# Writing out the remaining engine loops of a sixteen-image hybrid block

## The chip, the core and the metric

The kernel runs on one core of a Trainium2 chip. The core has five engines: TensorE (PE, with its weight loads shown apart as PEld), VectorE (DVE), ScalarE (ACT), GpSimd (POOL) and SyncE (SP, which here issues most DMAs). Each engine has a sequencer of its own that reads that engine's instructions in order, and the engines meet only at semaphores. The metric is the device time of one execution in microseconds (us), as the median of several runs.

## The reference

The input `x` is sixteen images of 56 by 56 pixels with 32 channels. Six residual steps are added to it, one after the other:

```python
x = x + _L0_conv_ref(_gn(x), ...)      # shifted 7x7 window attention, 4 heads
x = x + _L1_conv_ref(_gn(x), ...)      # triangle product: sigmoid gates, bikc,bkjc->bijc, two layer norms
t = _to_tokens(x)
t = t + _L2_attn_ref(_ln_t(t), ...)    # attention over all 3136 tokens of an image
t = t + _L2_ffn_ref(_ln_t(t), ...)     # 8 experts, the best 2 mixed
t = t + _L3_attn_ref(_ln_t(t), ...)    # a state space model, forward and backward
t = t + _L3_ffn_ref(_ln_t(t), ...)     # 8 experts again
```

All of it is float32.

## The kernel before, in words

The images stay in SBUF for the whole program as `X`: 128 partitions hold four images of 32 channels, and there are G = 4 such groups of T = 3136 tokens. A group is worked on in NCH = 7 chunks of CH = 448 columns. The program is a row of 18 phases; each has its own tiles and semaphores, and an all-engine barrier stands between two of them. Inside a phase every engine has a program of its own, written in Python, that runs over groups and chunks and waits on semaphores counted upward.

Most phases have their loops written out by Python: every instruction stands in the program once for each time that it runs, with its addresses and the semaphore values that it waits for as constants. In seven places a hardware loop (`eng.Fori`) is used instead. There the body stands in the program once, the loop's number lives in a register of the sequencer, and what depends on it is computed when it is needed: a slice such as `Xf[:, bass.ds(n * CH, CH)]` takes a register instruction in front of the instruction that uses it (FUSED_REGOPS in the trace), a wait such as `pe.wait_ge(normed, n - 3)` takes an ALU_OP, and each turn of the loop ends in a COMPARE_BRANCH. When a wait stands in front of an instruction with a computed address, it is the register instruction that holds the wait.

The places with such loops are these.

- `phase_ln`, a layer norm over 28 chunks, used four times (ln1 and ln2 with gain and shift, `affine`; ln3 and ln5 without). The first four and the last four chunks are written out already and 20 chunks run in a loop of five turns. Per chunk PE subtracts the mean (L240), ACT squares (L262), PE averages (L244), ACT takes Ln (L266) and Exp (L270), and DVE multiplies; with `affine` that is two instructions, L284 and then L287, which waits for it. The work is staggered: PE's chunk n + 4 waits for DVE's chunk n, and ACT squares a chunk two ahead before it takes Exp.
- `phase_window`, window attention over four groups. Each of PE, ACT and DVE runs a function `group(g, more)` that has 16 steps of scores, softmax and weighing, and then projects out group g and projects in group g + 1. Three groups are turns of a loop and the fourth is written out. POOL's loop has four turns.
- `phase_triangle`, four turns, one a group: gates and sigmoids (L1303, L1310 on PE, L1337, L1342 on ACT), products (L1321, L1362), transposes (L1326 on PE into a ring of three PSUM banks, emptied by L1368 on DVE).
- `phase_triangle_out`, 28 chunks in turns of four: PE multiplies (L1399), DVE gates (L1409), waits for that, and adds to `X` (L1411).
- `phase_attn_prep`, two turns of two groups: DVE splits into half-precision parts, PE and ACT prepare, and SP issues 28 DMAs a group to DRAM (L731, L735, L741).

Global attention itself, both expert phases and the state space model are written out already.

Of the kernel before, what the change touches and what calls it, by code (L numbers as in the profile page):

```python
# [17 lines left out]
G = B // QUAD  # L18
# [167 lines left out]
def phase_ln(nc, name, X, N, PS, const, affine=False, spill=None):  # L186


    DEPTH = 4
    NT = G * NCH  # L190
    with Phase(nc, name) as ph:
# [30 lines left out]
        def chunks(eng, step):  # L222

            for k in range(DEPTH):
                step(k, k)
            with eng.Fori(1, NT // DEPTH - 1) as i:
                for k in range(DEPTH):
                    step(i * DEPTH + k, k)
            for k in range(DEPTH):
                step(NT - DEPTH + k, k)  # L230
# [446 lines left out]
def phase_attn_prep(nc, N, PS, const, keys_d, queries_d, values_d, sigma_d):  # L677
# [6 lines left out]
    with Phase(nc, "prep") as ph:  # L684
# [29 lines left out]

        def by_two(eng, body):

            with eng.Fori(0, G // 2) as i:
                for u in range(2):
                    body(i * 2 + u, u)

# [67 lines left out]
        @block.vector  # L788
        def _(dve):
            dve.wait_ge(pe_step, 1)  # L790
            link = Link(dve, dve_step)
            link(dve.tensor_scalar(raw[:, :], PS[:, 0, 0:P], 1.0 / C, None, ALU.mult))
            link(dve.tensor_reduce(most[:, :], raw[:, :], AX.X, ALU.max, apply_absolute_value=True))
            dve.wait_ge(pe_step, 2)
            link(dve.tensor_reduce(top[:, :], PS[0:1, 1, 0:P], AX.X, ALU.max))
            dve.wait_ge(pe_step, 3)
            link(dve.tensor_scalar(sigma[:, :], PS[:, 2, 0:1], 1e-20, None, ALU.max))
            link(dve.reciprocal(inv[:, :], sigma[:, :]))

            dve.memset(vt[:, :, :, :, :].rearrange("p u q k c -> p (u q k) c")[:, :, C - 1:C], 1.0).then_inc(values_cleared, 1)  # L800
            dve.wait_ge(values_cleared, 1)
            dve.memset(vt[T - (KT - 1) * P:P].rearrange("p u q k c -> p (u q) k c")[:, :, KT - 1, C - 1:C], 0.0).then_inc(values_cleared, 1)
            dve.memset(NG[:, T:TPAD], 0.0).then_inc(values_cleared, 1)
            for u in range(2):
                dve.memset(token[:, u:u + 1], 0.0).then_inc(stored[u], 1)
            dve.tensor_scalar(scaled[:, :], raw[:, :], inv[:, 0:1], None, ALU.mult).then_inc(matrix_ready, 1)

            def split_group(i, u):
                g = i * 2 + u
                dve.wait_ge(stored[u], i * STORED + 1)  # L810

                dve.tensor_copy(NG[:, 0:T], N[:, bass.ds(g, 1), :].rearrange("p o t -> p (o t)")).then_inc(group_copied, 1)
                dve.wait_ge(group_copied, g + 1)
                dve.tensor_copy(nh[u][:, :], NG[:, 0:T]).then_inc(split, 1)
                dve.wait_ge(split, 2 * g + 1)
                dve.tensor_tensor(nl[u][:, :], NG[:, 0:T], nh[u][:, :], ALU.subtract).then_inc(split, 1)
                for c in range(NCH):
                    cols = slice(c * CH, (c + 1) * CH)
                    dve.wait_ge(query_ready, g * NCH + c + 1)
                    dve.tensor_copy(yh[u][:, cols], PS[:, c % 2, 0:CH]).then_inc(query_high, 1)  # L820
                    dve.wait_ge(query_high, g * NCH + c + 1)
                    dve.tensor_tensor(yl[u][:, cols], PS[:, c % 2, 0:CH], yh[u][:, cols], ALU.subtract).then_inc(query_split, 1)

            with dve.Fori(0, G // 2) as i:
                for u in range(2):
                    split_group(i, u)

# [422 lines left out]
def phase_triangle(nc, N, PS, const, gate_d):  # L1250
# [11 lines left out]
    with Phase(nc, "tri") as ph:  # L1262
# [21 lines left out]
        @block.sync  # L1284
        def _(sp):
            sp.dma_start(cst[:, :], const).then_inc(const_loaded, 16)
            with sp.Fori(0, G) as g:
                sp.wait_ge(sigmoid_ready, g * SIG + NCH)
                sp.dma_start(gate_d[:, bass.ds(g, 1), :].rearrange("p o t -> p (o t)"), gate).then_inc(gate_stored, 16)
            sp.wait_ge(gate_stored, 16 * G)  # L1290

        @block.tensor
        def _(pe):
            pe.wait_ge(const_loaded, 16)
            with pe.Fori(0, G) as g:
                pe.wait_ge(group_copied, g + 1)
                zk = ZG[:, :].rearrange("p (k j) -> p j k", j=IMG)
                for n in range(SIG):
                    if n >= SBANKS:
                        pe.wait_ge(sigmoid_ready, g * SIG + n - SBANKS + 1)  # L1300
                    bank = n % SBANKS
                    if n < NCH:
                        mm = pe.matmul(PS[:, bank, 0:CH], cst[:, at["wg"]], ZG[:, n * CH:(n + 1) * CH], start=True, stop=True)  # L1303
                    else:
                        for r in range(R4):
                            for h in range(HALVES):
                                i = ((n - NCH) * HALVES + h) * R4 + r
                                w = cst[:, at["wa"]] if i < IMG else cst[:, at["wb"]]
                                src = ZG[:, i * IMG:(i + 1) * IMG] if i < IMG else zk[:, i - IMG, :]
                                mm = pe.matmul(PS[half(h), bank, r * P:(r + 1) * P], src, w, start=True, stop=True)  # L1310
                    mm.then_inc(pre_ready, 1)
                pe.wait_ge(sigmoid_ready, g * SIG + SIG)
                for n in range(MOV):
                    if n >= VBANKS:
                        pe.wait_ge(moved, g * MOV + n - VBANKS + 1)
                    bank = SBANKS + n % VBANKS
                    for r in range(R8 if n < PRODUCTS else R4):
                        if n < PRODUCTS:
                            for h in range(HALVES):
                                ch = (n * HALVES + h) * R8 + r  # L1320
                                mm = pe.matmul(PS[half(h), bank, r * IMG:(r + 1) * IMG], a_k[:, :, ch], b_k[:, :, ch], start=True, stop=True)  # L1321
                        else:
                            if n == PRODUCTS and r == 0:
                                pe.wait_ge(moved, g * MOV + PRODUCTS)
                            j = (n - PRODUCTS) * R4 + r
                            mm = pe.transpose(PS[:, bank, r * P:(r + 1) * P], p_i[:, j, :], cst[:, at["ident"]])  # L1326
                    mm.then_inc(moved_ready, 1)

        @block.scalar
        def _(act):  # L1330
            act.wait_ge(zeroed, 3)
            with act.Fori(0, G) as g:
                for n in range(SIG):
                    act.wait_ge(pre_ready, g * SIG + n + 1)
                    bank = n % SBANKS
                    if n < NCH:
                        last = act.activation(gate[:, n * CH:(n + 1) * CH], PS[:, bank, 0:CH], ACT.Sigmoid)  # L1337
                    else:
                        for h in range(HALVES):
                            i = ((n - NCH) * HALVES + h) * R4  # L1340
                            out = a_k[0:IMG, i:i + R4, :] if i < IMG else b_k[0:IMG, i - IMG:i - IMG + R4, :]
                            last = act.activation(out, PS[half(h), bank, :].rearrange("k (i c) -> k i c", i=R4), ACT.Sigmoid)  # L1342
                    last.then_inc(sigmoid_ready, 1)

        @block.vector
        def _(dve):
            for a in (a_k, b_k):
                dve.memset(a[:, :, :], 0.0).then_inc(zeroed, 1)
            dve.memset(shared[:, :], 0.0).then_inc(zeroed, 1)
            with dve.Fori(0, G) as g:  # L1350
                def group(a):
                    return a[:, bass.ds(g, 1), :].rearrange("p o t -> p (o t)")

# [17 lines left out]
def phase_triangle_out(nc, X, N, PS, wf, gate_d):  # L1371

    with Phase(nc, "tri_out") as ph:
# [10 lines left out]
        NT, RING = G * NCH, 4  # L1384
# [7 lines left out]
        def _(pe):  # L1392
            pe.wait_ge(const_loaded, 16)
            for n in range(RING):
                pe.matmul(PS[:, n, 0:CH], cst[:, :], Nf[:, n * CH:(n + 1) * CH], start=True, stop=True).then_inc(ready, 1)
            with pe.Fori(1, NT // RING) as i:
                for k in range(RING):
                    pe.wait_ge(gated, i * RING + k - RING + 1)
                    pe.matmul(PS[:, k, 0:CH], cst[:, :], Nf[:, bass.ds((i * RING + k) * CH, CH)], start=True, stop=True).then_inc(ready, 1)  # L1399
# [1 line left out]
        @block.vector  # L1401
        def _(dve):
            dve.wait_ge(gate_loaded, 16)
            with dve.Fori(0, NT // RING) as i:
                for k in range(RING):
                    n = i * RING + k
                    cols = bass.ds(n * CH, CH)
# [43 lines left out]
def phase_window(nc, X, PS, norm, const):  # L1451
# [16 lines left out]
    with Phase(nc, "win") as ph:  # L1468
# [49 lines left out]
        def _(pe):  # L1518
# [94 lines left out]
            pe.wait_ge(const_ready, 1)  # L1613
            for c in range(NCH):
                project(0, c)
            with pe.Fori(0, G - 1) as g:
                group(g, True)
            group(G - 1, False)

# [1 line left out]
        def _(act):  # L1621
# [33 lines left out]
            act.preload_act_table_set(LN_EXP)  # L1655
            act.wait_ge(const_ready, 1)
            keep(0)
            with act.Fori(0, G - 1) as g:
                group(g, True)
            group(G - 1, False)  # L1660

        @block.gpsimd
        def _(pool):
            with pool.Fori(0, G) as g:
                for s in range(GROUPS):
                    pool.wait_ge(inv_ready, g * GROUPS + s + 1)
                    e = probs[0:USED, s % DEEP, :, 0:WT]
# [3 lines left out]
        def _(dve):  # L1671
# [86 lines left out]
            normed(0)  # L1758
            for c in range(0, NCH, 2):
                keep(0, c)  # L1760
            with dve.Fori(0, G - 1) as g:
                group(g, True)
            group(G - 1, False)

# [1050 lines left out]
```

## Time and profile before

| what | value |
|---|---|
| median of three runs | 5801.15 us (5791.68 to 5807.18) |
| profiled execution | 5802.97 us, its span 5801.2 us, mean granted clock 0.922 |
| PE busy | 4889.6 us (84% of the span), 43569 matmuls |
| DVE busy | 4334.7 us (75%), 7002 instructions |
| ACT busy | 2949.2 us (51%), 4614 instructions |
| POOL busy | 343.3 us (6%), 162 instructions |
| instruction loads | q8: 334 packets, 5.47 MB; q14: 124 packets, 1.02 MB |

The span runs from the first to the last instruction of the profiled execution, and 1.8 us lie around it. Busy time counts what the engine itself does; what its sequencer does (register instructions, branches, waits) is not counted. Because phases stand one behind the other with a barrier between, a phase's time is changed only by what ends last inside it.

### The profile page before, as it was taken

How to read it: one execution, taken by the hardware profiler on the slowest of the kernel's cores; microseconds unless marked ns; L12 is line 12 of the kernel's file. 1: busy time of each engine (PE TensorE's matmuls, PEld its weight loads, DVE VectorE, ACT ScalarE, POOL GpSimd, SP SyncE). 2: the span in 40 equal slices, each digit the busy share in tenths (PEclk: the TensorE clock that was granted, in tenths of full speed). 3: DMA queues.
4: the chain of work that ended last, by engine and by line, in shares of the span. 5: the costliest groups of instructions: out<-in, count | busy, mean ns of one | idle time of the engine just before them, and what ended most of it. 6: DMA issues, size and time to landing. Idle time of an engine off the chain costs nothing. (4 is left out here: it accounts for less than half of the span.)

```text
span 5801.2 us, 106293 instructions
## 1 busy us (share of the span) xinstructions
PE 4889.6 (84%) x43569; PEld 2162.7 (37%) x43569; DVE 4334.7 (75%) x7002; ACT 2949.2 (51%) x4614; POOL 343.3 (6%) x162
## 2 busy tenths in 40 slices
PE   3767757773999999999999996877999999999677
PEld 2454444631233332333333221323444444444323
DVE  7887785454888887888888771685888888888477
ACT  1233325351176666666666664315666666666220
POOL 0222220000000000000000002000000000000100
PEclk7878888997699999999999998888999999999879
DMA  1000000017000000000000102442111111110545
GB/s 52 2 2 2 2 2 24 23 46 190 15 12 15 15 15 24 20 15 15 15 15 15 29 7 60 117 107 81 41 35 29 41 35 29 41 35 18 127 114 134
DMA packets 92458, 234.56 MB, mean 40 GB/s; under 512 B 36736, under 2 KB 69504, under 8 KB 84608
## 3 DMA queue, kind: packets, MB, share of 16 engines
q1 hardware_dynamic: 91088, 221.38, 15.3%
q10 hardware_dynamic: 912, 6.69, 0.5%
q8 instruction: 334, 5.47, 0.4%
q14 instruction: 124, 1.02, 0.1%
HBM read 147.39 MB, written 80.41 MB: 39 GB/s over the span
## 5 line engine op out<-in xcount | busy, mean ns | idle before, releaser
L1050 DVE TENSOR_REDUCE attn_block_max<-PS 128x1 f32<-128x448 f32 x2800 | 1549.3, 617 | 325.6 <-PE PS L952 321.3
L1036 ACT ACTIVATE attn_probs<-PS,attn_sigma 128x896 f32<-128x896 f32 (+1 forms) x1456 | 1347.3, 975 | 635.9 <-PE PS L983 635.8
L952 PE MATMUL PS<-attn_keys,attn_queries 96*128 96x448 f16 x2800 | 1011.0, 368 | 76.4 <-DMA attn_queries<-queries_d 63.1
L983 PE MATMUL PS<-attn_queries,attn_keys 98*128 98x448 f16 x2800 | 952.6, 355 | 27.9 <-ACT attn_probs L1036 24.1
L997 PE MATMUL PS<-attn_probs,attn_values 128*32 128x448 f32 x5600 | 750.3, 552 | 2.3 <-ACT attn_probs L1036 2.3
L952 PEld LDWEIGHTS PS<-attn_keys,attn_queries 96*128 96x128 f16 x2800 | 272.9, 97 | 909.4 <-DVE attn_block_max L1050 710.9
L2426 DVE TENSOR_TENSOR mamba_mix<-mamba_ex,mamba_gs 128x896 f32<-128x896 f32 x448 | 486.2, 1085 | 18.0 <-DVE mamba_xs L2405 10.6
L2209 ACT ACTIVATE mamba_ex<-PS 128x448 f32<-128x448 f32 x896 | 438.0, 541 | 113.2 <-PE PS L2060 112.0
L983 PEld LDWEIGHTS PS<-attn_queries,attn_keys 98*128 98x128 f16 x2800 | 260.0, 98 | 260.7 <-ACT attn_probs L1036 128.5
L2072 PE MATMUL PS<-mamba_mix,mamba_xe 128*32 128x112 f32 x7168 | 269.5, 264 | 50.2 <-DVE mamba_mix L2426 45.4
L640 DVE TENSOR_TENSOR ffn_xe<-ffn_rep,PS 128x896 f32<-128x896 f32 x224 | 240.0, 1084 | 61.9 <-PE PS L427 57.7
L1549 PE MATMUL PS<-win_const,win_probs 128*128 128x128 f32 x1024 | 172.3, 315 | 124.8 <-DVE win_attn_t L1701 116.8
L2060 PE MATMUL PS<-mamba_mov,mamba_stat 128*128 128x448 bf16 x896 | 248.2, 359 | 0.0
L2072 PEld LDWEIGHTS PS<-mamba_mix,mamba_xe 128*32 128x32 f32 x7168 | 171.9, 109 | 172.3 <-issue 103.6
L997 PEld LDWEIGHTS PS<-attn_probs,attn_values 128*32 128x32 f32 x5600 | 121.3, 108 | 288.0 <-issue 261.9
L1668 POOL TENSOR_TENSOR win_probs<-win_probs,win_inv 113x1568 f32<-113x1568 f32 x64 | 182.9, 2857 | 631.8 <-DVE win_inv L1746 631.8
L427 PE MATMUL PS<-ffn_gate_t,ffn_sel 96*128 96x448 bf16 x448 | 136.9, 401 | 80.4 <-DVE ffn_xe L640 74.4
L1651 ACT ACTIVATE win_ot<-PS 128x196 f32<-128x196 f32 x64 | 21.3, 333 | 335.3 <-PE PS L1562 335.3
L1549 PEld LDWEIGHTS PS<-win_const,win_probs 128*128 128x128 f32 x1024 | 128.7, 159 | 161.2 <-DVE win_attn_t L1701 147.0
L1701 DVE TENSOR_TENSOR win_attn_t<-PS,win_rel_mask 128x512 f32<-128x512 f32 x256 | 164.4, 673 | 28.8 <-PE PS L1549 28.5
L1070 DVE COPY attn_result<-PS 33x448 f32<-33x448 f32 x112 | 69.1, 617 | 148.9 <-PE PS L964 140.5
L1182 POOL MEMSET attn_add_row<- 32x3136 f32 x4 | 10.8, 2704 | 2750.1 <-POOLq L50 2749.9
(301 smaller groups left out, 7168.9 us busy)
## 6 DMA issues: line engine op xcount, KB each, us to landing
ffn_rep<-tokens_d SPq DMA_DIRECT2D x224, 224.0 KB, 4.5
mamba_taps<-tokens_d SPq DMA_DIRECT2D x64, 392.0 KB, 6.9
tokens_d<-N SPq DMA_DIRECT2D x12, 1568.0 KB, 5.1
out_d<-mamba_out SPq DMA_DIRECT2D x32, 392.0 KB
mamba_add_val<-out_d SPq DMA_DIRECT2D x16, 784.0 KB, 34.4
attn_keys<-keys_d SPq DMA_DIRECT2D x16, 588.0 KB, 5.3
attn_queries<-queries_d SPq DMA_DIRECT2D x16, 588.0 KB, 7.2
sums_d<-attn_result SPq DMA_DIRECT2D x16, 404.2 KB
```

What stands on the lines that cost most here:

```text
L640: dve.tensor_tensor(xe[:, k % 2, q], rep[:, k % REPS, q:q + 1, :].to_broadcast([P, SIDES, CH]), PS[:, bank:bank + SIDES, 0:CH], ALU.mult). ...
L952: pe.matmul(ring_bank(n)[:, 0:CH], queries[u][0:PARTS, n // NCH * P:(n // NCH + 1) * P], keys[u][0:PARTS, n % NCH * CH:(n % NCH + 1) * CH] ...
L983: mm = pe.matmul(PS[:, 2 * ((s + u) % 2) + k % 2, 0:CH], keys[u][:, k * P:(k + 1) * P], queries[u][:, s // PAIRS * CH:(s // PAIRS + 1) * C ...
L997: mm = pe.matmul(PS[side, SUMS_BANK, 0:CH], values[u][:, k, :], probs[:, (c + u) % 2, k // 2 % 4, k % 2, :], start=(k < SIDE), stop=(k >= ...
L1036: act.activation(probs[:, (c + u) % 2, p % 4, 0:n, :], PS[:, bank:bank + n, 0:CH], ACT.Exp, scale=sigma[:, 0:1]).then_inc(probs_ready, 1)
L1050: dve.tensor_reduce(block_max[:, n // NCH, n % NCH:n % NCH + 1], ring_bank(n)[:, 0:CH], AX.X, ALU.max).then_inc(ring_used, 1)
L1549: mm = pe.transpose(PS[:, 4 + q % 2, n * P:(n + 1) * P], probs[:, s % DEEP, lanes:lanes + 2, :].rearrange("p h m -> p (h m)"), cst[:, at[" ...
L1668: pool.tensor_tensor(e, e, inv[0:USED, s % 2, :].unsqueeze(2).to_broadcast([USED, LANES, WT]), ALU.mult).then_inc(probs_ready, 1)
L2060: pe.matmul(PS[:, 5 + d, 0:CH], stat[:, s, d, r, :], mov[:, s, d, r, :], start=True, stop=True).then_inc(S["e_ready"], 1)
L2072: mm = pe.matmul(PS[C * g:C * g + C, 7, r * CHUNK:(r + 1) * CHUNK], xe[:, s, lanes:lanes + C], mix[:, r % 2, d, h, :], start=odd == 0, sto ...
L2209: act.activation(ex[:, r % 2, d].rearrange("p h l -> p (h l)"), PS[:, 5 + d, 0:CH], ACT.Exp).then_inc(S["exp_ready"], 1)
L2426: dve.tensor_tensor(mix[:, r % 2], ex[:, r % 2], g, ALU.mult).then_inc(S["mix_done"], 1)
```

## The change: what it does

Every `Fori` becomes a Python `for` with the same range, so that each body stands in the program once a turn, with constant addresses and constant semaphore values. Order, tiles, semaphores and work stay as they are. The diff, cut to one hunk of each kind (PE, ACT, DVE, SP and POOL have the same edit at 14 places in all):

```diff
@@ phase_ln @@
-            with eng.Fori(1, NT // DEPTH - 1) as i:
+            for i in range(1, NT // DEPTH - 1):
                 for k in range(DEPTH):
                     step(i * DEPTH + k, k)
@@ phase_attn_prep (by_two, for SP, PE and ACT; split_group for DVE) @@
-            with eng.Fori(0, G // 2) as i:
+            for i in range(0, G // 2):
@@ phase_triangle (SP, PE, ACT, DVE) @@
-            with pe.Fori(0, G) as g:
+            for g in range(0, G):
@@ phase_triangle_out (PE; DVE likewise from 0) @@
-            with pe.Fori(1, NT // RING) as i:
+            for i in range(1, NT // RING):
@@ phase_window (PE, ACT, DVE; POOL over all G) @@
-            with pe.Fori(0, G - 1) as g:
+            for g in range(0, G - 1):
                 group(g, True)
             group(G - 1, False)
```

## Rows read from the trace of the kernel before

**Rows 1.** Stages: stretch, length; busy PE, PEld, DVE, ACT, POOL; clock; DMA share, GB/s.

```profile
64.27:836.92 772.65, 522.35 (x8488) 356.66 (x8488) 621.21 (x802) 232.90 (x489) 182.86 (x64) 0.83 0.01 3
...
918.22:1150.57 232.35, 171.32 (x2200) 150.72 (x2200) 110.48 (x127) 86.64 (x144) 0.00 (x0) 0.89 0.07 29
...
1313.12:1437.21 124.09, 48.55 (x161) 25.21 (x161) 62.66 (x79) 14.49 (x28) 0.00 (x0) 0.73 0.84 211
```

**Rows 2.** PE's branches, by line: ns min/median/max, first and last start.

```profile
L1616 PEldq COMPARE_BRANCH  x3: 83/3735/3750, 302.0 to 680.1; - x3
...
L226 PEldq COMPARE_BRANCH  x20: 76/210/233, 880.9 to 3951.3; - x20
```

**Rows 3.** Timeline at the window's first turn and its last: start, us, what, idle.

```profile
300.95 0.88 DVE L1731 TENSOR_TENSOR X<-PS,X 128x196 f32 x6
306.06 0.94 PEld L1527 LDWEIGHTS PS<-win_km,win_qt 32*49 32x49 f32 x32 [6.89 <-issue]
...
679.11 0.88 DVE L1731 TENSOR_TENSOR X<-PS,X 128x196 f32 x6
...
680.34 0.96 PEld L1527 LDWEIGHTS PS<-win_km,win_qt 32*49 32x49 f32 x32 [3.00 <-issue]
```

**Rows 4.** First and last softmax maximum of window groups 1, 2, 3.

```profile
L1739 DVE TENSOR_REDUCE win_top<-PS x16: 1728/1781/1792, 307.8 to 429.6; 113x32 f32<-113x1568 f32 x16
...
L1739 DVE TENSOR_REDUCE win_top<-PS x16: 1728/1781/1791, 498.3 to 617.0; 113x32 f32<-113x1568 f32 x16
...
L1739 DVE TENSOR_REDUCE win_top<-PS x16: 1728/1781/1793, 682.0 to 801.1; 113x32 f32<-113x1568 f32 x16
```

**Rows 5.** Timeline of ln1: a chunk written out, then one in the loop.

```profile
870.92 0.68 DVE L284 SCALAR_TENSOR_TENSOR ln_rstd<-PS,ln_const,ln_rstd 128x448 f32<-128x448 f32 x1 [7.97 <-ACT ln_rstd L270]
...
871.64 0.45 DVE L287 TENSOR_SCALAR N<-ln_rstd,ln_const 128x448 f32<-128x448 f32 x1
...
872.15 0.30 PEld L240 LDWEIGHTS PS<-N,ln_const 128*128 128x128 f32 x2 [0.86 <-DVE N L287]
...
884.73 0.68 DVE L284 SCALAR_TENSOR_TENSOR ln_rstd<-PS,ln_const,ln_rstd 128x448 f32<-128x448 f32 x1 [0.74 <-ACT ln_rstd L270]
...
885.56 0.45 DVE L287 TENSOR_SCALAR N<-ln_rstd,ln_const 128x448 f32 x1
...
886.16 0.30 PEld L240 LDWEIGHTS PS<-N,ln_const 128*128 128x128 f32 x2 [0.97 <-issue]
```

**Rows 6.** ACT's Exp: looped ln1, looped ln3, expert phase's written-out norm.

```profile
L270 ACT ACTIVATE ln_rstd<-ln_sq x16: 567/568/569, 877.1 to 903.3; 128x448 f32<-128x448 f32 x16
...
L270 ACT ACTIVATE ln_rstd<-ln_sq x19: 567/568/568, 1277.6 to 1304.7; 128x448 f32<-128x448 f32 x19
...
L531 ACT ACTIVATE ffn_rstd<-ffn_sq x9: 567/568/568, 3628.3 to 3640.3; 128x448 f32<-128x448 f32 x9
```

**Rows 7.** Timeline of DVE in triangle's output, one chunk in the loop.

```profile
1246.65 0.62 DVE L1409 TENSOR_TENSOR tri_out_mix<-PS,tri_out_gate 128x448 f32<-128x448 f32 x1
1247.39 0.63 DVE L1411 TENSOR_TENSOR X<-X,tri_out_mix 128x448 f32 x1
...
1247.93 0.62 DVE L1409 TENSOR_TENSOR tri_out_mix<-PS,tri_out_gate 128x448 f32<-128x448 f32 x1
```

**Rows 8.** Timeline of the triangle: DVE's transposes of one group.

```profile
1092.24 6.91 DVE L1368 TENSOR_SCALAR N<-PS 128x224 f32 x14 [0.75 <-PE PS L1326]
```

**Rows 9.** Preparation: SP's register instruction, then stretches with the columns of Rows 1.

```profile
L731 SPq MOVE keys_d<-prep_nh x32: 29/29/38, 1327.8 to 1417.3; - x32
...
1340.00:1350.00 10.00, 8.73 (x30) 4.49 (x29) 9.11 (x11) 3.08 (x7) 0.00 (x0) 0.87 0.99 286
...
1410.00:1420.00 10.00, 0.00 (x0) 0.00 (x0) 0.00 (x0) 0.00 (x0) 0.00 (x0) 0.50 0.99 221
```

**Rows 10.** The page: busy time by engine, and instruction loads (packets, MB, share).

```profile
PE 4889.6 (84%) x43569; PEld 2162.7 (37%) x43569; DVE 4334.7 (75%) x7002; ACT 2949.2 (51%) x4614; POOL 343.3 (6%) x162
...
q8 instruction: 334, 5.47, 0.4%
```

More of the change, by code:

```diff
@@ L822, in split_group @@
                     dve.tensor_tensor(yl[u][:, cols], PS[:, c % 2, 0:CH], yh[u][:, cols], ALU.subtract).then_inc(query_split, 1)
-            with dve.Fori(0, G // 2) as i:
+            for i in range(0, G // 2):
                 for u in range(2):
@@ L1286, in _ @@
             sp.dma_start(cst[:, :], const).then_inc(const_loaded, 16)
-            with sp.Fori(0, G) as g:
+            for g in range(0, G):
                 sp.wait_ge(sigmoid_ready, g * SIG + NCH)
@@ L1294, in _ @@
             pe.wait_ge(const_loaded, 16)
-            with pe.Fori(0, G) as g:
+            for g in range(0, G):
                 pe.wait_ge(group_copied, g + 1)
@@ L1331, in _ @@
             act.wait_ge(zeroed, 3)
-            with act.Fori(0, G) as g:
+            for g in range(0, G):
                 for n in range(SIG):
@@ L1349, in _ @@
             dve.memset(shared[:, :], 0.0).then_inc(zeroed, 1)
-            with dve.Fori(0, G) as g:
+            for g in range(0, G):
                 def group(a):
@@ L1403, in _ @@
             dve.wait_ge(gate_loaded, 16)
-            with dve.Fori(0, NT // RING) as i:
+            for i in range(0, NT // RING):
                 for k in range(RING):
@@ L1657, in _ @@
             keep(0)
-            with act.Fori(0, G - 1) as g:
+            for g in range(0, G - 1):
                 group(g, True)
@@ L1663, in _ @@
         def _(pool):
-            with pool.Fori(0, G) as g:
+            for g in range(0, G):
                 for s in range(GROUPS):
@@ L1760, in _ @@
                 keep(0, c)
-            with dve.Fori(0, G - 1) as g:
+            for g in range(0, G - 1):
                 group(g, True)
```

## The prediction, written before the changed kernel ran

> **What bounds the kernel now.** I read the busy times by stage first, because a barrier stands between any two phases and only what ends last inside a phase counts. The reader should see that the touched phases are a small part of the span: the window takes 772.65 us, the triangle 232.35, the preparation 124.09 [rows 1], and the four layer norms and the triangle's output are shorter still. Everything else, global attention and the state space model above all, is written out already and stays. In the window no engine is busy all the time (DVE 621 of 773 us); in the preparation the DMA share is 0.84, against 0.01 and 0.07 in the other two [rows 1]. Next I looked at the turns of the loops: who stands still, and for how long. Last I looked for places where the same work runs once from a loop and once written out, because there the price of the loop can be read straight off: the window's last group against the ones before, the first chunks of a layer norm against its loop, and the norm inside the expert phase against ln3.
>
> **The change part by part.** What goes away is of three kinds: the branch, the register instruction in front of a computed address, and the ALU instruction in front of a computed wait value.
>
> *The window's turn.* PE's two taken branches at L1616 take 3.74 us, against 0.21 us in the short loop of the layer norm; the third, not taken, takes 83 ns [rows 2]. Is it on the path? DVE's last addition ends at 300.95 + 0.88 = 301.83, and PE's next weight load starts at 306.06, 4.23 us later. At the last turn the same step goes from 679.11 + 0.88 = 679.99 to 680.34, which is 0.35 us [rows 3]. DVE, ACT and POOL all wait for these scores, so nothing covers it. Each of two turns gives 4.23 - 0.35 = 3.88 us, and the 83 ns branch with a little register work at all three gives some 0.3 us more. Together 8.1 us.
>
> *The window's steps.* Fifteen step intervals take 121.8 us in group 1 and 118.7 in group 2, both looped, and 119.1 in group 3, written out [rows 4]. The written-out one lies between the looped ones, so addresses and waits cost nothing here: DVE's sequencer runs them while DVE computes. I take 0. The bounds are a loss of 0.4 and a gain of 2.7 us a group, by the two pairs.
>
> *The affine layer norms, ln1 and ln2.* This is a circle of waits, so delays in it count. Exp of chunk m releases L284 and L287 on DVE, L287 releases PE's chunk m + 4, ACT squares that, and only then takes Exp of m + 2. Written out, L287 starts 871.64 - 870.92 - 0.68 = 0.04 us after L284 ends; in the loop it is 885.56 - 884.73 - 0.68 = 0.15. PE starts 872.15 - 871.64 - 0.45 = 0.06 us after L287 written out, and 886.16 - 885.56 - 0.45 = 0.15 in the loop [rows 5]. The wait there sits on the register instruction, whose own time comes after the semaphore. So a round of two chunks loses 0.11 + 0.09 = 0.20 us. The looped pace is (903.3 - 877.1)/15 = 1.75 us a chunk, or 3.50 a round [rows 6]; ACT's own floor, read off next, is 3.0 a round, so 3.30 is still above it and the whole 0.20 comes through. Ten rounds a phase make 2.0 us, two phases 4.0. PE's own 0.21 us branch lies inside PE's waiting time.
>
> *The plain layer norms, ln3 and ln5.* The loop runs at (1304.7 - 1277.6)/18 = 1.51 us a chunk and the written-out norm of the expert phase at (3640.3 - 3628.3)/8 = 1.50 [rows 6]. ACT's three instructions set that pace in both. I take 0; if that cover were gone the cost would be the 0.09 us a round of above, 0.9 us a phase.
>
> *Triangle's output.* DVE goes from L1409 to L1411, which needs its result. The gap is 1247.39 - 1246.65 - 0.62 = 0.12 us [rows 7], against 0.04 for the same kind of pair written out [rows 5]. The next L1409 starts 0.09 us before L1411 ends, so its register work is hidden already. DVE's pace is 1247.93 - 1246.65 = 1.28 us and DVE sets the end of the phase once its gate has landed: 28 times 0.08 is 2.2 us.
>
> *The triangle.* Sigmoids run back to back on ACT and products on PE, so nothing comes from there; the turn itself hides behind DVE's copy of the next group. What is left is the transposes: 14 of L1368 in 6.91 us, in a ring of three banks where PE waits for DVE and DVE for PE [rows 8]. L1368 writes to a computed address, so its wait sits on a register instruction too, and I take the 0.10 us of the layer norm's two gaps [rows 5]. It counts once in three instructions, some 4.3 times a group, four groups: 1.7 us. The bounds are 0, if DVE's own pace is the limit, and 14 x 4 x 0.10 = 5.6, if every one of them counts.
>
> *The preparation.* SP issues 112 DMAs, each with register work such as a MOVE of 29 ns in front, from 1327.8 us on [rows 9]. But the DMA share is 0.99 both while DVE still works and in the tail when no engine does [rows 9], so SP waits for the DMAs and its own work lies under theirs. I take 0. If that cover were gone, what can be won is the time in which the DMAs stand idle: 16% of 124.09 us is 19.9 [rows 1], of which 1327.8 - 1313.1 = 14.7 lie before the first store [rows 9], which leaves 5.2 us as the upper bound.
>
> *What is added.* Longer programs have to be brought in. The triangle's loop runs 2200/4 = 550 matmuls and as many weight loads a group [rows 1], which makes 3 x 1100 new instructions. Today 43569 matmuls and as many loads run, and all but 3300 repeats of them came in as 334 packets, or 5.47 MB [rows 10]: some 250 instructions a packet, so about 13 packets more. The window's body, 8488/4 x 2 = 4244 instructions [rows 1], already needs some 17 packets a group, and the written-out group shows no loss for it [rows 4]. I take 0, with the bounds under the rivals.
>
> The sum is 8.1 + 4.0 + 2.2 + 1.7 = 16.0 us. The profiled execution's span of 5801.2 becomes 5785.2, its time of 5802.97 becomes 5787.0. That execution lies 1.8 us above the median of the runs shown, so against the median the forecast is 5801.15 - 16.0 = 5785.1 us.
>
> **The rivals.**
>
> *The pause at the window's turn stays.* If the 3.74 us were the price of bringing in the code of the next group, and not of jumping to it, a program without jumps would pay it too. For it speaks that the short loops' branches cost only 0.21 us [rows 2]. Against it speaks the last turn, where the code behind is new as well and PE goes on after 0.35 us [rows 3]. Then 7.8 us are missing: 5792.9. The Trainium skill, page "Advanced Engine Details and Errata", section "Control Flow Timing", gives about 108 ns for a compare-and-branch; by that figure three turns would give an estimated 0.3 us and the total would be close to this rival's. The trace does not agree with it: 0.21 us in the short loop and 3.74 in the window [rows 2].
>
> *SP's issue sets the preparation.* Then 5.2 us more come: 5779.9. The DMA share of 0.99 speaks against it.
>
> *Written-out code stalls PE: slower.* The place is the triangle, whose body stays on the engine between turns today. If each of its 13 new packets stopped PE as the window's turn does, for 3.74 us, that is 49 us on top of -16.0, so 5834; from five packets on (18.7 us) the change is a loss. Against it speak 17 packets in window group 3 without a loss [rows 4], and the expert norm at the pace of a loop [rows 6].
>
> *The clock shifts.* Groups 1 and 2 have the same code and differ by 3.1 us [rows 4], at a mean granted clock of 0.83 in this stage [rows 1], between the levels of 1.2 and 2.4 GHz. With everything behind the first turn shifted, three later window groups may come out 3.1 us better or worse: up to 9 us either way, 5776 to 5794.
>
> **How the numbers follow.** The forecast, a gain of 12 to 21 us, has 0.55; the pause that stays 0.10; SP's issue 0.08; stalls 0.09; the clock 0.18, half each way. The runs of one kernel spread from 5791.68 to 5807.18, so 0.3% (17.4 us, below 5783.7) is about what can be told from no change. The forecast lies just inside it. Of its 0.55 I put 0.23 beyond 17.4 us, for the 2.7 us of a window group and the triangle's bound are gains that I left out; with SP's issue and the better half of the clock, faster gets 0.40. Slower is 0.08, nearly all of the stalls, and the same is left with 0.52. The range takes in the clock both ways with the upper bounds of preparation and transposes below, and the pause that stays with a worse clock above: 5770 to 5799.
>
> **What would show it.** Right: no branch at the window's turn and PE back within 0.4 us; ln1 and ln2 some 2 us shorter with 0.04 and 0.06 us in the two gaps; a pace of 1.20 us in the triangle's output; ln3, ln5 and the preparation unchanged within 1 us; more instruction packets and no gap at them. Wrong: a pause of microseconds on PE where nothing is waited for, a preparation that ends much sooner or later, or window groups whose steps differ by more than the 3.1 us.

## The result, and the profile after

| | before | after |
|---|---|---|
| median of 20 runs each | 5802.28 us (5788.76 to 5810.82) | 5787.8 us (5778.73 to 5798.53) |
| span of the profiled execution | 5801.2 us | 5787.8 us |

The ratio is 0.9975, with a 95% interval of 0.9969 to 0.9981: 14.5 us less, 0.25%, clear of the noise, though less than the 0.3% that the prediction took for the least that can be told from no change. The forecast was 16.0 us less. The phases as the two profiles have them:

| phase (us) | before | after | difference |
|---|---|---|---|
| window | 772.65 | 766.30 | -6.35 |
| ln1, ln2 | 55.71, 56.92 | 54.75, 52.28 | -0.96, -4.64 |
| triangle | 232.35 | 235.50 | +3.15 |
| triangle's output | 55.04 | 53.52 | -1.52 |
| ln3, ln5 | 50.59, 56.34 | 50.20, 58.15 | -0.39, +1.81 |
| preparation | 124.09 | 121.99 | -2.10 |

Stages, as in [rows 1] (length; busy PE, PEld, DVE, ACT, POOL; clock; DMA share, GB/s). Work is the same; the triangle's clock fell from 0.89 to 0.85.

```profile
64.35:830.65 766.30, 516.70 (x8488) 352.43 (x8488) 621.60 (x802) 232.94 (x489) 182.81 (x64) 0.85 0.01 3
910.65:1146.15 235.50, 174.39 (x2200) 153.83 (x2200) 109.07 (x127) 82.82 (x141) 0.00 (x0) 0.85 0.08 30
1302.14:1424.13 121.99, 51.74 (x161) 28.52 (x161) 62.59 (x79) 14.69 (x28) 0.00 (x0) 0.68 0.86 214
```

No branch is left at L1616 or L226 [rows 2]. The window's first and last turn, as in [rows 3]: PE's weight load now starts 303.41 - 302.48 - 0.87 = 0.06 us after DVE's last addition, and 0.05 at the last turn, where it was 4.23 and 0.35. The gain is 2 x 4.17 + 0.3 = 8.64 us.

```profile
302.48 0.87 DVE L1731 TENSOR_TENSOR X<-PS,X 128x196 f32<-128x196 f32 x6
303.41 0.60 PEld L1527 LDWEIGHTS PS<-win_km,win_qt 32*49 32x49 f32 x32 [2.71 <-DVE X L1731]
...
671.96 0.88 DVE L1731 TENSOR_TENSOR X<-PS,X 128x196 f32<-128x196 f32 x6
672.89 0.94 PEld L1527 LDWEIGHTS PS<-win_km,win_qt 32*49 32x49 f32 x32 [2.71 <-DVE X L1731]
```

The softmax maxima of groups 1 to 3, as in [rows 4]: 121.7, 120.4 and 120.4 us for fifteen steps, where it was 121.8, 118.7 and 119.1. Group 3 was written out in both kernels and differs by 1.3 us, so this is no effect of the loops.

```profile
L1739 DVE TENSOR_REDUCE win_top<-PS x16: 1726/1782/1792, 304.7 to 426.4; 113x32 f32<-113x1568 f32 x16
...
L1739 DVE TENSOR_REDUCE win_top<-PS x16: 1728/1782/1792, 490.3 to 610.7; 113x32 f32<-113x1568 f32 x16
...
L1739 DVE TENSOR_REDUCE win_top<-PS x16: 1728/1782/1792, 674.6 to 795.0; 113x32 f32<-113x1568 f32 x16
```

One chunk of ln1 where the loop was, as in [rows 5]: L287 starts 880.89 - 880.18 - 0.68 = 0.03 us after L284 ends (0.15 in the loop), PE 881.40 - 880.89 - 0.45 = 0.06 after L287 (0.15). Exp as in [rows 6]: sixteen of ln1 take 24.8 us between first and last, 1.65 a chunk instead of 1.75.

```profile
880.18 0.68 DVE L284 SCALAR_TENSOR_TENSOR ln_rstd<-PS,ln_const,ln_rstd 128x448 f32<-128x448 f32 x1 [0.33 <-ACT ln_rstd L270]
...
880.89 0.45 DVE L287 TENSOR_SCALAR N<-ln_rstd,ln_const 128x448 f32<-128x448 f32 x1
...
881.40 0.30 PEld L240 LDWEIGHTS PS<-N,ln_const 128*128 128x128 f32 x2 [0.46 <-DVE N L287]
...
L270 ACT ACTIVATE ln_rstd<-ln_sq x16: 567/568/568, 871.4 to 896.2; 128x448 f32<-128x448 f32 x16
```

Triangle's output, DVE, as in [rows 7]: the pace is 1237.13 - 1235.94 = 1.19 us instead of 1.28. From its first to its last gating DVE takes 32.24 us instead of 34.66; 1.1 us of that went back because the gate landed later: the first gating starts 19.65 us into the phase instead of 18.56.

```profile
1235.94 0.62 DVE L1409 TENSOR_TENSOR tri_out_mix<-PS,tri_out_gate 128x448 f32<-128x448 f32 x1
1236.59 0.63 DVE L1411 TENSOR_TENSOR X<-X,tri_out_mix 128x448 f32<-128x448 f32 x1
1237.13 0.62 DVE L1409 TENSOR_TENSOR tri_out_mix<-PS,tri_out_gate 128x448 f32<-128x448 f32 x1
```

The triangle's transposes in the second group, as in [rows 8]: 6.38 us instead of 6.91.

```profile
1033.34 6.38 DVE L1368 TENSOR_SCALAR N<-PS 128x224 f32<-128x224 f32 x14 [0.81 <-PE PS L1326]
```

SP's first DMA issues of the preparation, which had the register instructions of [rows 9] in front of them: of before, then of after (start, us). The second issue of before takes 3.10 us. An instruction packet of 16 KB is under way there, from 0.23 us before the first issue on, for 3.51 us; after has none.

```profile
1327.82 0.36 SPq L731 DMA_DIRECT2D keys_d<-prep_nh  x1
1328.37 3.10 SPq L731 DMA_DIRECT2D keys_d<-prep_nl  x1
1331.65 1.10 SPq L731 DMA_DIRECT2D keys_d<-prep_nh  x2
```

```profile
1316.78 0.34 SPq L731 DMA_DIRECT2D keys_d<-prep_nh  x1
1317.16 0.42 SPq L731 DMA_DIRECT2D keys_d<-prep_nl  x1
1317.63 1.28 SPq L731 DMA_DIRECT2D keys_d<-prep_nh  x2
```

Busy time and instruction loads, as in [rows 10]: 11 packets more.

```profile
PE 4888.7 (84%) x43569; PEld 2168.9 (37%) x43569; DVE 4334.8 (75%) x7002; ACT 2947.4 (51%) x4611; POOL 343.2 (6%) x162
...
q8 instruction: 345, 5.65, 0.4%
```

### The profile page after: what moved, and what is told of

Its sections match the earlier page's. It is cut to its first block and busy times, and to the rows that moved or that the text cites. A ratio compares the mean times of both kernels' runs of the same rounds, so it can differ in the third digit from the quotient of the medians.

```text
span 5787.8 us, 103928 instructions
## 1 busy us (share of the span) xinstructions
PE 4888.7 (84%) x43569; PEld 2168.9 (37%) x43569; DVE 4334.8 (75%) x7002; ACT 2947.4 (51%) x4611; POOL 343.2 (6%) x162
## 5 line engine op out<-in xcount | busy, mean ns | idle before, releaser
L2426 DVE TENSOR_TENSOR mamba_mix<-mamba_ex,mamba_gs 128x896 f32<-128x896 f32 x448 | 486.6, 1086 | 18.4 <-DVE mamba_xs L2405 10.6
L997 PEld LDWEIGHTS PS<-attn_probs,attn_values 128*32 128x32 f32 x5600 | 121.3, 108 | 287.6 <-issue 261.6
```

The costliest lines, as they stand in the source:

```text
L997: mm = pe.matmul(PS[side, SUMS_BANK, 0:CH], values[u][:, k, :], probs[:, (c + u) % 2, k // 2 % 4, k % 2, :], start=(k < SIDE), stop=(k >= ...
L2426: dve.tensor_tensor(mix[:, r % 2], ex[:, r % 2], g, ALU.mult).then_inc(S["mix_done"], 1)
```

## The experiments

Ratios are against runs of the kernel before on the same chip, with the 95% interval.

**The window's turn.** First its four loops alone, then PE's alone:

```diff
-            with pe.Fori(0, G - 1) as g:      # L1616; window_only: ACT, DVE and POOL too
+            for g in range(0, G - 1):
```

> The kernel before with the four loops of the window alone written out (PE, ACT, DVE and POOL), every other loop kept. Theory (the branch of PE at the window's turn is what the change removes): each of the two turns goes from 4.23 us between DVE's last addition and PE's next weight load to at most 0.35 us, the window's stretch becomes some 8 us shorter than 772.65 us, less or more by up to 3 us where its granted clock differs, and the total lies near 5802.3 - 8 = 5794 us. Every other phase keeps its length within the 1 us in which unchanged code is seen to vary, the triangle within 4 us (clock). Rival (the pause is the price of code that is new to the engine, however it is reached): PE pauses by some 3.7 us at the same two places, and the total stays at 5802 us. Rival (addresses and waits in the steps count too): the fifteen steps of a group become shorter by 1 us or more at an equal clock, and the total falls below 5790 us.

> The kernel before with one loop of the window written out, that of PE (its matmuls and weight loads); ACT, DVE and POOL keep their loops, and so do all other phases. Theory: only PE's branch of 3.74 us is on the path, those of ACT and DVE take 0.04 to 0.07 us; so this one line brings the whole 8 us of the window, about 5794 us. Rival (the turn is paid by whichever engine jumps, or by all four jumping at once): DVE or ACT now hold the turn up, and less than 4 us come.

Measured: 5785.8 us, 0.9974 (0.9961 to 0.9988), and 5792.0 us, 0.9984 (0.9975 to 0.9993). In both PE is back 0.05 or 0.06 us after DVE's last addition at every turn. The first turn with PE's loop alone written out, 298.29 - 297.36 - 0.88 = 0.05 us:

```profile
297.36 0.88 DVE L1731 TENSOR_TENSOR X<-PS,X 128x196 f32 x6
298.29 0.54 PEld L1527 LDWEIGHTS PS<-win_km,win_qt 32*49 32x49 f32 x32 [2.71 <-DVE X L1731]
```

So PE's loop alone causes the pause, and by the totals 9 us (interval 4 to 14.5) of the 14.5 hang on that one line. The first total is some 8 us lower than I expected, which lies at the edge of its interval; the intervals of the two runs overlap. The steps are no shorter (120.96, 120.41, 119.24 us). Over all profiles the window takes 771 to 778 us with PE's branch (5 kernels) and 756 to 766 without (9), on average 12 us apart, more than the 8.64 of the turns. Of the rest, 2.3 us on average stand between a group's last maximum and its last addition: this takes 61.5 to 63.1 us, but 57.6 to 58.7 in 6 of 27 turns without the branch and in 1 of 15 with it. The granted clock tells them apart: it is 0.86 to 0.90 in these seven stretches and 0.78 to 0.83 in the others. The steps of all four groups make up another 1.2 (482.5 us against 481.3), well inside their spread from kernel to kernel, 475 to 487. Why some turns get the better clock is not shown.

Why is this branch dear and those of the other loops not? In the triangle I gave PE's loop a longer body, each instruction issued two or four times (so the same values are written again):

```diff
-  mm = pe.matmul(...)          # all four places of phase_triangle
+  for _ in range(2):           # 4 in triangle_x4
+      mm = pe.matmul(...)
```

> The kernel before with every PE instruction of the triangle's loop issued four times (the same values are written again): 2200 matmuls and as many weight loads a group instead of 550, so that the body of PE's loop is as long as the window's, 2122 of each. Nothing else differs; the triangle becomes much longer. Read from it is only PE's branch back at L1295, 0.21 us in the kernel before. Theory (the price of the branch follows the length of the body that it jumps back over): 3 to 4 us, as at the window's turn. Rival (what makes the window's branch dear is something else in that phase): 0.2 us.

> The kernel before with every PE instruction of the triangle's loop issued twice (the same values are written again), a body of 1100 matmuls and as many weight loads. With 550 the branch back took 0.21 us, with 2200 it took 3.3 to 3.9 us. If the price grows with the length, it is about 1.3 us here; if it is one step, paid by every body that is too long to stay with the engine, it is either 0.2 or 3.3 to 3.9 us.

The branch back at L1295 (ns min/median/max), with two and then with four times the body:

```profile
L1295 PEldq COMPARE_BRANCH  x4: 83/3551/3878, 1027.3 to 1294.6; - x4
```

```profile
L1295 PEldq COMPARE_BRANCH  x4: 83/3512/3850, 1121.3 to 1670.3; - x4
```

0.21 us with 1100 instructions, 3.3 to 3.9 with 2200 and with 4400: one step, and no growth behind it. The Trainium skill, page "Runtime: NRT & Kernel Launch", section "Instruction fetch mechanics", gives PE an instruction memory of 2048 instructions and says that a taken branch whose target is not in the "current 2-page window" waits for a fetch. The step between 1100 and 2200 agrees with the 2048; a branch back over 1100, which is more than two pages of 256, did not wait.

**Everything but the window.**

```diff
 # the changed kernel with the four Fori of phase_window put back
```

> The changed kernel with the four loops of the window put back; layer norms, triangle, triangle's output and preparation stay written out. Theory: the window keeps its two branches of 3.7 us and a length near 772.65 us; ln1 and ln2 gain 2.0 us each between their first and last L287, triangle's output 2.2 us, the triangle's transposes 0.4 us a group, so the total is about 8 us below the kernel before, near 5794 us. Together with the run that writes out the window alone it makes up the whole of the 14.5 us. Rival (the window's gain is the whole of it): 5802 us. On the preparation: the changed kernel was 2.1 us shorter there, where one DMA issue of SP took 3.1 us in the kernel before, beside an instruction packet. If that was an accident of that execution, this run and the other one show issues below 1.3 us whichever way the preparation is written; if the loop's code causes it, it is there in the runs with the loop and absent here.

Measured: 5800.7 us, 0.9992 (0.9983 to 1.0001). PE's branches are back (3.98 and 3.60 us). ln1 and ln2 take 43.67 and 43.68 us from the first to the last L287, as expected, triangle's output 32.24; the triangle, though, 236.87 us. The total gained 4.6 us by the ratio, 1.0 by the medians, instead of 8; its interval, from no gain to 9.9 us, holds both my 8 and the rival's 0, so the terms stand on the readings inside the phases and not on this total. On the preparation: its issues stay at or below 1.42 us here and at or below 1.27 in the next run, which keeps SP's loop, so the 3.1 us issue is not the loop's.

**One engine at a time.** To see which wait costs what:

```diff
-            chunks(pe, step)                      # phase_ln, PE
+            chunks(pe, step, name == "ln2")       # True: written out
-            chunks(dve, step)                     # phase_ln, DVE
+            chunks(dve, step, name == "ln1")
 # and DVE's loops of phase_triangle and phase_triangle_out written out
```

> The kernel before with one engine written out in each of four phases, so that each is read by itself: ln1 with DVE's loop alone, ln2 with PE's loop alone, the triangle and its output with DVE's loops alone. The window keeps its loops. Theory (a wait value that is computed in a register costs about 0.1 us after the semaphore, on each engine in the circle): from the first to the last L287, ln1 goes from 45.70 to about 44.6 us (ten rounds by 0.11), ln2 from 45.69 to about 44.8 us (ten by 0.09); triangle's output gets its whole gain, a pace of 1.20 us instead of 1.28 and 2.2 us; the triangle's fourteen transposes at the full clock take 6.4 us instead of 6.9. The total is about 5802.3 - 1.1 - 0.9 - 2.2 - 2 = 5796 us, with the triangle's clock good for 3 us either way. Rival (it is PE's side alone that counts in the layer norm): ln1 45.7 and ln2 43.7 us. Rival (PE's waits set the transposes): they stay at 6.9 us.

Measured: 5799.0 us, 0.9992 (0.9983 to 1.0001). L287 (line 291 here) in ln1 and ln2, from first to last 44.60 and 44.78 us:

```profile
L291 DVE TENSOR_SCALAR N<-ln_rstd,ln_const x28: 452/453/454, 877.6 to 922.2; 128x448 f32<-128x448 f32 x28
...
L291 DVE TENSOR_SCALAR N<-ln_rstd,ln_const x28: 452/453/455, 1167.7 to 1212.5; 128x448 f32 x20, 128x448 f32<-128x448 f32 x8
```

Both terms hold by themselves: 0.11 us a round on DVE, 0.09 on PE. Triangle's output gets its whole 2.4 us from DVE, and so do the transposes:

```profile
1098.28 6.40 DVE L1372 TENSOR_SCALAR N<-PS 128x224 f32<-128x224 f32 x14 [0.75 <-PE PS L1330]
```

**The circle cut.** If a circle of waits sets the pace of these norms, cutting it elsewhere must pay too:

```diff
-                    pe.wait_ge(normed, n - DEPTH + 1)
+                    pe.wait_ge(scaled if affine else normed, n - DEPTH + 1)
...
+                if affine and n >= DEPTH:
+                    act.wait_ge(normed, n - DEPTH + 1)
                 act.wait_ge(log_ready, n + 1)
```

> The changed kernel with the circle of ln1 and ln2 cut shorter: PE's centring matmul of a later chunk waits for L284, which is the last to read the bank, and not for L287, which follows 0.04 us later and takes 0.45 us; ACT's Exp waits for L287 of four chunks before instead, since it writes what L287 reads. Theory (the circle of waits sets the pace of these norms, as the prediction's 0.20 us a round has it): a round of two chunks, 3.32 us in the changed kernel, falls by up to 0.49 us and is then held by ACT at 3.0 us; from the first to the last L287 it takes 39.9 to 40.5 us instead of 43.67, in both norms, and the total is about 7 us below the changed kernel. Rival (DVE's or ACT's own work sets the pace): 43.7 us, no change; the added waits of ACT could cost 0.1 us a chunk, 2.8 us a norm.

Measured: 5780.0 us, 0.9962 (0.9948 to 0.9975). From first to last L287 (line 289 here) 39.88 and 39.89 us, the 39.85 of the plain norm ln3. So the circle did set the pace, and moving one wait in it (with one added on ACT) was worth 7.6 us in the two norms.

```profile
L289 DVE TENSOR_SCALAR N<-ln_rstd,ln_const x28: 452/453/456, 860.5 to 900.3; 128x448 f32<-128x448 f32 x28
...
L289 DVE TENSOR_SCALAR N<-ln_rstd,ln_const x28: 453/454/455, 1147.8 to 1187.7; 128x448 f32<-128x448 f32 x28
```

What holds the norms now is PE, and not ACT as the expectation had it. PE's four passes of a chunk (L240 and L244, two each) start 0.376 us apart without a gap, as its passes do in a gate stage of the triangle at the full clock (below), and 4 x 0.376 = 1.50 us is the pace of a chunk: 872.69 - 871.19. ACT's square (L262) starts 0.04 us after PE's L240 ends in every chunk of the four norms, so ACT waits for PE there. The plain norms have the same spacing, in the kernel before too.

```profile
871.19 0.91 PE L240 MATMUL PS<-N,ln_const 128*128 128x448 f32 x2
...
871.94 0.92 PE L244 MATMUL PS<-ln_sq,ln_const 128*128 128x448 f32 x2
...
872.14 0.54 ACT L262 ACTIVATE ln_sq<-PS 128x448 f32<-128x448 f32 x1
...
872.69 0.92 PE L240 MATMUL PS<-N,ln_const 128*128 128x448 f32 x2
```

**The triangle.** It became 3 us longer, and every run with DVE written out has it at 235.5 us or more, against 230 to 233 in the kernels that keep all of its loops at their old length (three). What differs is PE's gate stage: 5.53 us where all its matmuls run at the full clock (the higher of the two levels, 2.4 GHz), else 6.9 to 8.5. The four gate stages took 25.69 us before and 28.72 after. Third group, of before and of after (ns of one, min/median/max):

```profile
L1303 PE MATMUL PS<-tri_ZG,tri_const x14: 539/539/643, 1049.8 to 1054.8; 128*128 128x448 f32 x14
```

```profile
L1303 PE MATMUL PS<-tri_ZG,tri_const x14: 539/539/1112, 1041.4 to 1047.9; 128*128 128x448 f32 x14
```

Four runs, each the changed kernel with one edit:

```diff
 # triangle_dve_loop:
-            for g in range(0, G):
+            with dve.Fori(0, G) as g:
 # triangle_delay, ahead of the copy into ZG:
+                dve.memset(pad[:, :], 0.0).then_inc(padded, 1)        # 512 columns
 # transposes_slowed and transposes_graded, ahead of L1368:
+                        dve.memset(pad[...], 0.0).then_inc(padded, 1) # 1 column; 96, 150, 200, 96
```

> The changed kernel with one loop put back, that of DVE in the triangle. In the runs so far the triangle takes 229.9 to 232.7 us where DVE loops and 235.5 to 236.9 us where it is written out, though each group's transposes are 0.5 us faster written out: PE's gate stage (L1303) takes 5.5 us in most groups of the one and 7.1 to 7.2 us in nearly all groups of the other. Theory (the written-out DVE changes where PE's granted clock falls, and that costs more than the transposes give): with the loop back the triangle takes 230 to 233 us, its transposes 6.9 us again, its gate stage 5.5 us in two groups or more, and the total is 3 to 5 us below the changed kernel. Rival (an accident of where the phase starts): the triangle stays at 235 us or above, and the total is the changed kernel's or 2 us more.

> The changed kernel with one more DVE instruction per triangle group, a clear of 512 columns of a tile that nobody reads, in front of the copy that starts the group: about 0.5 us of waiting in each of four groups, some 2 us of work more. It tells apart why PE's gate stage runs at the lower clock in the written-out triangle. Theory one (the place of the stage in time: a group of 51.05 us meets the full clock each time, one that is half a microsecond shorter drifts off it): the delay restores the old length of a group, gate stages of 5.5 us come back while the transposes keep 6.4 us, and the triangle takes 230 to 233 us, faster by 3 us in spite of more work. Theory two (PE's denser transposes themselves bring the lower clock after them): the gate stages stay at 7.1 to 7.2 us and the triangle takes 237.5 us, 2 us more than the changed kernel.

> The changed kernel with each of DVE's transposes in the triangle (L1368) held back by one tiny clear in front of it, 128x1, about 0.06 us; PE's transposes, which wait for their banks, become less dense, as they were beside DVE's loop. So far PE's gate stage took 5.5 us in 8 of 16 groups with DVE's loop and in 0 of 20 groups without it, also where a delay was put in front of the group. Theory (dense transposes bring the lower clock into what follows): the transposes take 6.7 to 7.3 us at the full clock, gate stages of 5.5 us come back in one of the last three groups or more, and the triangle takes 230 to 235 us, below the changed kernel's 235.5 though every transpose is slower. Rival (it has to do with the loop and not with the pace of the transposes): no gate stage of 5.5 us, and the triangle takes 236 to 239 us.

> The changed kernel with a wider clear in front of each of DVE's transposes in the triangle, 96, 150, 200 and 96 columns in the four groups (some 0.1 to 0.2 us by the clear of 7168 columns, 6.03 us). With a clear of one column the transposes had become faster, 6.03 us instead of 6.4, so that run did not slow them. So far, behind a group whose transposes ran wholly at the full clock, PE's next gate stage took 5.5 us in 9 of 10 groups with DVE's loop (transposes 6.9 us) and in 0 of 8 groups without it (6.0 to 6.4 us). Theory (dense transposes bring the lower clock into the next gate stage): here the transposes take 6.9 us or more at the full clock, and the gate stage behind such a group takes 5.5 us, so that a group comes down to 51 to 52 us although the written-out code stays. Rival (it has to do with the loop, not with the pace of the transposes): every gate stage takes 7 us or more.

| run | us, ratio (interval) | triangle | gate stage by group | transposes by group |
|---|---|---|---|---|
| triangle_dve_loop | 5785.5, 0.9977 (0.9966 to 0.9987) | 235.73 | 7.19, 7.22, 7.22, 5.53 | 8.32, 8.30, 6.95, 6.94 |
| triangle_delay | 5788.8, 0.9982 (0.9973 to 0.9991) | 240.17 | 8.30, 6.99, 7.22, 7.23 | 6.40, 7.99, 7.98, 7.98 |
| transposes_slowed | 5788.9, 0.9982 (0.9973 to 0.9991) | 237.06 | 6.88, 7.22, 7.22, 7.20 | 7.88, 7.97, 6.39, 7.89 |
| transposes_graded | 5791.1, 0.9983 (0.9974 to 0.9992) | 240.99 | 6.98, 7.12, 6.94, 5.53 | 8.49, 8.94, 9.44, 8.50 |

The 6.03 us in the last expectation is a misreading of mine (it is the time of the clears); the transposes there took 6.39, so one column changed nothing. My theories did not hold as written: putting the loop back did not shorten the triangle (235.73), and the delay did not bring the full clock back. Over all profiles, the two with a longer PE body left out, the gate stage took 5.53 us in 9 of 20 groups with DVE's loop and in 1 of 28 without it. That one, the last group of transposes_graded, shows that the loop itself is not needed. Nor does DVE's loop alone account for it: seven of the nine groups are in the three kernels that keep every loop of the triangle, and with DVE's loop alone it is 2 of 8. In transposes_graded no group had its transposes wholly at the full clock (14 or more of 56 matmuls in each ran at the lower), so the density of the transposes was not put to the test as meant. Whether that density decides, or where the stage falls in time, stays open; and the totals, within 6 us of each other, do not tell these kernels apart.

**Both edits.**

```diff
 # bank_early, and in phase_triangle:
-            for g in range(0, G):
+            with dve.Fori(0, G) as g:
```

> The changed kernel with both edits that gave most so far: PE's centring waits for L284 in ln1 and ln2, and DVE's loop in the triangle stays a loop. From the changed kernel, 7.6 us less in the two norms, and in the triangle between nothing and 4 us less, by how soon its groups find the full clock: about 5787.8 - 9 = 5779 us. If the loop gives nothing, it is the same as with the norms' edit alone, 5780 us.

Measured: 5771.4 us, 0.9955 (0.9940 to 0.9971), the fastest kernel here. The triangle takes 235.39 us, as with the norms' edit alone (235.67), so the loop gave nothing; the intervals of the two overlap.

## Why the prediction was right, and where it was not

- **The window's turn** (8.1 us forecast): 8.64, because 0.05 us remain at a turn, where the sum had left some 0.25 (0.35 less 0.1 of register work). The rival of a pause that stays is refuted: PE meets new code at each turn and is back in 0.05 us.
- **The window's steps** (0): nothing that could be told from group 3. All four groups together took 3.0 us longer in this profile, which is most of why the phase shows 6.35 and not 8.64.
- **ln1 and ln2** (4.0): 2.02 each from the first to the last L287. The phases themselves show -0.96 and -4.64, since their starts moved by +1.06 and -2.62 us: the granted clock stood at 0.50 to 0.61 for the first 6 us of ln1 before and at 0.50 to 0.57 for 8 us after, and in ln2 at 0.50 to 0.71 for 8 us before and at 1.00 after. The criterion "some 2 us shorter" should have named the rounds, not the phase.
- **Triangle's output** (2.2): 2.4 of DVE's pace, 1.5 in the phase, since the gate landed later. The prediction took its landing as fixed. In the eight kernels whose profile has a 16 KB instruction packet under way during that load (after is one, at 6.6 us), the load ends 18.9 to 19.8 us into the phase, in the other six 17.9 to 18.4. So the added code was probably not free here; that the packet delays the load was not tested by itself.
- **ln3, ln5** (0): from first to last chunk 39.85 us in both kernels. The pace was right, but not its reason: PE's four passes set it, not ACT's three instructions (The circle cut). ln5's phase moved by 1.8 us all the same, outside its chunks.
- **The triangle** (1.7 less): this step failed. The transposes gave 0.53 us a group at the full clock, a little more than the 0.43 forecast. But "the turn itself hides" and "Sigmoids run back to back on ACT and products on PE, so nothing comes from there" left out that the time around the transposes is spent at a granted clock which can change: gate stages that had taken 5.53 us took 7.07 and 7.23, and two of the four transposing stretches (one before) hold 16 of 56 matmuls at the lower clock and take 8.0 us. The phase lost 3.15, of which the gate stages are 3.0. The prediction had a rival for the clock, but in the window alone. Why the clock falls there stays open.
- **The preparation** (0, unchanged within 1 us): 2.10 shorter. The reasoning on loop code holds: with SP's loop and no packet at the first issue it takes 121.4 to 121.7 us (three kernels), written out 121.2 to 122.1. What went is the 3.1 us issue. It stands in all three kernels whose profile has an instruction packet under way at SP's first two issues (124.1 to 124.9 us), and in none of the other eleven. All 46 issues of SP over 1.6 us in the fourteen profiles, in whatever phase, have such a packet under way, and none of some 15000 without one took over 1.57 us; but of the 1577 issues with one, half took 0.32 us or less. That the one causes the other is the likely reading; I did not test it by itself.
- **Added code** (0): 11 packets more on q8 instead of 13, and no pause on PE at them. The count is near by luck: the run with everything but the window written out has 16 more (350), and writing out the window saves 4 or 5 (330 and 329), which the estimate had left out. The rival of stalls in the triangle fell: gate stages of 5.53 us occur with PE's code written out too.

The forecast was 2.7 us from the median. Read inside the phases, the turn, the norms, the output and the transposes came to 8.64 + 4.04 + 2.42 + 2.12 = 17.2 us, and the preparation's 2.1 came on top. The triangle took back 5.3 (its phase lost 3.15 where the transposes gave 2.12), and the later gate 1.1. 17.2 + 2.1 - 5.3 - 1.1 = 12.9, beside 13.4 between the two profiles and 14.5 between the medians: misses of opposite sign helped the total, and that is luck. What is left (the window's steps, the starts of the norms, phases that nobody changed) goes either way by up to 3 us each. The totals of the runs that write out the window alone, 15.1 us less (7 to 22.6), and everything else, 4.6 (0 to 9.9), are too wide to test the forecast's split into 8.1 and 7.9.

## What to carry to other kernels

Price a hardware loop by where its turn stands and by the length of its body: here a long body of PE whose turn nothing covers cost 4 us a turn, a short one nothing that could be seen. A computed wait cost about 0.1 us here, and it counted where it stood on the path: in a circle of waits, or between two instructions of the engine that sets the pace (the triangle's output). When such a circle shows, look for the wait that is later than it needs to be: moving that one wait gave 7.6 us in two norms, on top of the 4 of writing them out. Before naming the engine that sets a pace, look at which one starts its instructions without a gap while the other starts just behind it. Read effects from inside a phase, first to last instruction of one kind: phase lengths of unchanged code moved by several us between profiles (the second expert phase 287.6 to 297.2).

## What the runs showed of the hardware

PE's branch back took 0.21 us over a body of 1100 instructions and 3.3 to 4.0 us over 2200, 4244 and 4400, with no growth between them. ACT's and DVE's branches at the window's turn took 0.04 to 0.07 us. PE's float32 passes of 448 columns started 0.376 us apart at the full clock when nothing held them. An issue of SP's DMA in the preparation, 0.3 to 1.6 us otherwise, took 3.0 to 3.1 us beside a 16 KB instruction packet, and the gate load of the triangle's output ended about 1 us later in the kernels with such a packet under way; both are seen together, not shown as cause. PE's gate stage of the triangle took 5.53 us in 9 of 20 groups with DVE's loop and in 1 of 28 without it, and 6.9 to 8.5 us in the others, where part of it ran at the lower clock; what brings that clock there stays open.
